# Router spread over two pipeline steps, biases folded into weights, VectorE's middle part reordered

**Profile.** One profiled execution on the slowest core, in us unless ns is written; L12 is line 12 of the kernel. 1 busy time (PEld: TensorE's weight loads), 2 busy tenths in 40 slices (PEclk: granted clock), 3 DMA queues, 4 the chain that ended last, 5 costly groups with the idle time before them and its releaser, 6 DMA issues. The chain is left out here.

```text
span 2080.1 us, 46413 instructions
## 1 busy us (share of the span) xinstructions
PE 1940.8 (93%) x14153; PEld 1796.4 (86%) x14154; DVE 1375.2 (66%) x4575; ACT 1253.7 (60%) x2743; POOL 961.6 (46%) x926
## 2 busy tenths in 40 slices
PE   2899999999999999999999999998599999999997
PEld 2789888889899888888889988986399999999997
DVE  5567787777777787777877778756755555433332
ACT  3566666656676666666666666644256656555564
POOL 2124443443445444444434544343344444677777
PEclk9899999999999999999999999998599999999999
DMA  5101112111121111111111111003343434677775
GB/s 152 31 21 42 42 42 63 55 50 42 43 65 60 43 42 42 64 59 45 42 43 67 57 42 42 32 32 112 93 124 122 130 120 134 135 125 127 125 129 73
DMA packets 125382, 151.38 MB, mean 73 GB/s; under 512 B 17986, under 2 KB 112752, under 8 KB 125171
## 3 DMA queue, kind: packets, MB, share of 16 engines
q1 hardware_dynamic: 84902, 79.92, 13.9%
q0 software_dynamic: 38720, 67.82, 13.4%
q10 hardware_dynamic: 1552, 1.09, 0.2%
HBM read 76.70 MB, written 74.15 MB: 73 GB/s over the span
## 5 line engine op out<-in xcount | busy, mean ns | idle before, releaser
L1161 POOL TENSOR_TENSOR rs<-vp,minus_half 128x4 f32<-128x4 f32 (+1 forms) x128 | 174.8, 1365 | 680.2 <-DVE vp L728 575.0
L1186 POOL DMA_INDIRECT routed<-pay,idx x248 | 240.7, 970 | 87.9 <-issue 87.9
L1221 POOL DMA_INDIRECT out<-ysb,isel x136 | 211.0, 1552 | 69.2 <-issue 52.7
L1114 DVE TENSOR_TENSOR hTl<-bank,hTh 128x512 fp32r<-128x512 f32 x136 | 94.1, 692 | 199.1 <-ACT hTh L663 199.1
L1218 POOL DMA_INDIRECT out<-ysb,isel x136 | 133.9, 985 | 172.4 <-DVE ysb L1124 147.6
L663 ACT ACTIVATE hTh<-bank 128x512 fp32r<-128x512 f32 x136 | 81.3, 598 | 218.3 <-PE bank L1469 218.3
L706 DVE SCALAR_TENSOR_TENSOR hl<-bank,hh 128x512 fp32r<-128x512 f32 x192 | 128.1, 680 | 123.4 <-ACT hh L480 121.4
L719 DVE BATCH_NORM_STATS2 st<-x 128x6 f32<-128x256 f32 x512 | 177.4, 408 | 3.0 <-DMA x<-in_x 1.7
L1249 PE MATMUL bank<-w1h,gTh 128*128 x544 | 166.4, 306 | 1.2 <-DVE gTl L1108 0.7
L1108 DVE SCALAR_TENSOR_TENSOR gTl<-bank,gTh 128x512 fp32r<-128x512 f32 x136 | 94.0, 691 | 98.1 <-ACT gTh L653 97.1
L1251 PE MATMUL bank<-w1h,gTl 128*128 x544 | 154.9, 285 | 0.0
(11 more groups left out here) (262 smaller groups left out, 6988.9 us busy)
## 6 DMA issues: line engine op xcount, KB each, us to landing
g<-routed SPq DMA_DIRECT2D x272, 130.5 KB, 2.3
adj<-in_adj SPq DMA_DIRECT2D x31, 512.0 KB, 4.7
x<-in_x SPq DMA_DIRECT2D x31, 512.0 KB, 4.0
out<-ysb,isel POOLq DMA_INDIRECT x272, 3.6
routed<-cst SPq DMA_DIRECT2D x32, 130.5 KB, 3.4
routed<-pay,idx POOLq DMA_INDIRECT x256, 3.9
w1l<-in_w SPq DMA_DIRECT2D x16, 256.0 KB, 6.2
adj<-in_adj ACTq DMA_DIRECT2D x1, 512.0 KB, 5.3
```

The costliest lines, as they stand in the source:

```text
L1114: V.tensor_tensor(hTl[v][:, :], ps[4 + v][:, :], hTh[v][:, :].bitcast(fp32), ALU.subtract).then_inc(hT_lo, 1)
L1161: G.tensor_tensor(rs[q][:, 0:cols], vp[q][:, 0:cols], minus_half[:, 0:cols], ALU.pow).then_inc(pow_ready[q], 1)
L1186: G.indirect_dma_start(out=routed[i], out_offset=bass.IndirectOffsetOnAxis(ap=idx[s][:, i, t:t + 1], axis=0), in_=pay[s][:, t, :], in_offs ...
L1221: G.indirect_dma_start(out=out, out_offset=at, in_=ysb[q][:, i, :], in_offset=None, bounds_check=TOK - 1, oob_is_err=False, compute_op=ALU ...
```

**Starting point.**

| what | value |
|---|---|
| median of 3 runs | 2082.61 us (2080.15 to 2085.09) |
| the profiled execution, its own time | 2082.34 us |
| its span in the profile | 2080.1 us |
| TensorE (PE) busy | 1940.8 us, 93% |
| VectorE (DVE) busy | 1375.2 us, 66% |
| ScalarE (ACT) busy | 1253.7 us, 60% |
| GpSimd (POOL) busy | 961.6 us, 46% |
| one step of the first stage, in its middle | about 43 us |

**Task.**

```python
# x, adj: 64 graphs of 256 nodes, 256 features, fp32
x = x + L0_gnn(layernorm(x), adj, W, b)
#   relu( (D^-1/2 adj D^-1/2) @ (xn @ W.T + b) )
x = x + L0_ffn(layernorm(x), ...)
#   shared MLP 256-256-128-256, plus 2 of 4 small experts 256-128-64-256,
#   chosen by softmax(x @ gW + gb); relu after the first and second layer
x = x + L1_gnn(layernorm(x), adj, W, b)
#   the same with self loops and a node mask
x = x + L1_ffn(layernorm(x), ...)
#   router picks 2 of 8 experts 256-256-256 with gelu, for every token
```

**Change tried.**

- The first products of the graph layers (T0, T1), S1, the four E1 and the gate product have their bias folded into the weights: 1.0 is added to the transposed activations when they are split (`high_lifted`, `low_lifted`), and TensorE computes, once, column sums of the weights minus the bias, which VectorE adds to the weights, scaled (`column_sums`, `fold`). S2 keeps its bias product.
- The router's pair k-3 is normalised and transposed in step k, and its logits, choices and positions follow in the next step (E_), so there are 36 steps for 35; the scatter buffers are four for two.
- The relu of a graph layer is written back to its bank by ScalarE, and the residual add is made by VectorE from the bank; before, GpSimd made it from SBUF.
- VectorE's list of a step is ordered anew, and ScalarE's and TensorE's with it; the output products of B (O1) are done graph by graph.
- The first step waits for the first weight matrix alone and the second for all the others; these are folded and split during the first step.

```diff
+B0 = {"g0": 0, "g1": D, "sb1": 2 * D, "gb": 3 * D, "eb1": 3 * D + E0, "sb2": 3 * D + E0 + E0 * EH1}
+FOLDED = B0["sb2"]
+B0_COLS = FOLDED + P
+LIFT = 1.0
...
+        BIAS_OF = {"g0": ("g0", D), "g1": ("g1", D), "sW1": ("sb1", D), "gW": ("gb", E0), "eW1": ("eb1", E0 * EH1)}
+
+        def fold_products(i):
+
+            for name, o in fold_places(i):
+                yield o, bias_row(*BIAS_OF[name]), [by_expert[:, :, k, :] if name == "eW1" else by_k(name)[:, k, :] for k in range(KD)]
...
-        STEPS = PAIRS + RING - 1
-        FIRST = RING
+        STEPS = PAIRS + RING
+        FIRST = RING + 1
...
+            def high_lifted(job, n, dst):
+
+                full(job, n)
+                nc.scalar.activation(dst, ps[BANK[job]][:, :], ACT.Copy, bias=LIFT).then_inc(hi_done[BANK[job]], 1)
...
-            def conv_out(job, n, dst, gph, d):
-
+            def conv_out(name, n, gph, d):
+
+                job = f"{name}g{gph}"
                 full(job, n)
                 for i in range(2):
+                    half = ps[BANK[job]][:, i * D:(i + 1) * D]
                     t = 2 * gph + i
-                    ins = nc.scalar.activation(dst[:, t, :], ps[BANK[job]][:, i * D:(i + 1) * D], ACT.Relu, scale=d[:, t:t + 1])
-                ins.then_inc(bank_free[BANK[job]], 1)
+                    ins = nc.scalar.activation(half, half, ACT.Relu, scale=d[:, t:t + 1])
+                ins.then_inc(conv_scaled[name], 1)
...
+            def split_high(i):
+
+                lo, hi = W0_SPLIT[i:i + 2]
+                if i < 3:
+                    act.wait_ge(folded, i + 1)
+                else:
+                    act.wait_ge(w_loaded, 8 * 16)
+                nc.scalar.activation(w0h[:, lo:hi], stage[:, lo:hi], ACT.Copy).then_inc(w_hi, 1)
+
...
+            def low_lifted(job, n, dst, hi):
+
+                dve.wait_ge(hi_done[BANK[job]], val(n, HI_USES[BANK[job]], HI_USE[job]))
+                V.scalar_tensor_tensor(out=dst, in0=ps[BANK[job]][:, :], scalar=LIFT, in1=hi, op0=ALU.add, op1=ALU.subtract)\
+                    .then_inc(bank_free[BANK[job]], 1)
...
+            def residual(n, name, q):
+
+                job = f"{name}g{q}"
+                dve.wait_ge(conv_scaled[name], val(n, 2, q + 1))
+                half = x[slot(n)][:, 2 * q:2 * q + 2, :].rearrange("p a b -> p (a b)")
+                V.tensor_tensor(half, half, ps[BANK[job]][:, :], ALU.add).then_inc(bank_free[BANK[job]], 1)
...
+            def fold(i):
+
+                dve.wait_ge(fold_sum, i + 1)
+                for ins in [V.scalar_tensor_tensor(out=w, in0=sums, scalar=1.0 / (LIFT * D), in1=w, op0=ALU.mult, op1=ALU.add)
+                            for w, sums in fold_views(i)]:
+                    pass
+                ins.then_inc(folded, 1)
...
+                chain = choices(b, e, B, E_) if B or E_ else iter(())
                 go = lambda: next(chain, None)
                 if k[1] == 0 and k[2] == 0:
                     lead_rows(a)
                     lead_adj(a)
+                if C_:
+                    stats(c, "2", x[slot(c)])
+                if B:
+                    for i in range(KD):
+                        low_lifted(f"xT1k{i}", b, xTlB[:, i, :], xThB[:, i, :].bitcast(fp32))
+                if D_:
+                    summed(d, "M1")
+                    stats(d, "3", x[slot(d)])
                 if A:
                     low_scaled("T0g0", a, TlA, ThA, 0, dsc[slot(a)][:, 0, :])
-                if B:
-                    for i in range(KD):
-                        low(f"xT1k{i}", b, xTlB[:, i, :], xThB[:, i, :].bitcast(fp32))
-                if C_:
-                    stats(c, "2", x[slot(c)])
+                go()
+                go()
                 if A:
                     low_scaled("T0g1", a, TlA, ThA, 1, dsc[slot(a)][:, 0, :])
-                if B:
-                    for m in range(2):
-                        low(f"S1m{m}", b, hl[:, m, :], hh[:, m, :].bitcast(fp32), ALU.max)
                 go()
                 go()
                 go()
+                if D_:
+                    row_scales(d)
+                go()
+                go()
+                if B:
+                    low("S1m0", b, hl[:, 0, :], hh[:, 0, :].bitcast(fp32), ALU.max)
+                go()
+                if B:
+                    low("S1m1", b, hl[:, 1, :], hh[:, 1, :].bitcast(fp32), ALU.max)
                 for i in range(KD):
                     if C_:
-                        low(f"xT2k{i}", c, xTlY[:, i, :], xThY[:, i, :].bitcast(fp32))
-                    go()
-                for i in range(2):
-                    if B:
-                        low(f"E1e{i}", b, hl[:, 2 + i, :], hh[:, 2 + i, :].bitcast(fp32), ALU.max)
-                    go()
+                        low_lifted(f"xT2k{i}", c, xTlY[:, i, :], xThY[:, i, :].bitcast(fp32))
+                for mark in chain:
+                    if mark == "gates":
+                        break
+                if B:
+                    low("E1e0", b, hl[:, 2, :], hh[:, 2, :].bitcast(fp32), ALU.max)
+                    low("E1e1", b, hl[:, 3, :], hh[:, 3, :].bitcast(fp32), ALU.max)
+                for _ in chain:
+                    pass
+                if B:
+                    low("S2", b, s2l[:, :], s2h[:, :].bitcast(fp32), ALU.max)
+                if C_:
+                    low_scaled("T1g0", c, TlY, ThY, 0, dsc[slot(c)][:, 1, :])
                 if starts(k):
                     dve.wait_ge(x_loaded[slot(nxt)], x_value(nxt))
                     stats(nxt, "0", x[slot(nxt)])
                     degree_factors(nxt)
-                if B:
-                    low("S2", b, s2l[:, :], s2h[:, :].bitcast(fp32), ALU.max)
-                go()
-                for q in range(2):
-                    if C_:
-                        low_scaled(f"T1g{q}", c, TlY, ThY, q, dsc[slot(c)][:, 1, :])
-                    go()
-                for i in range(2):
-                    if B:
-                        low(f"E1e{2 + i}", b, hl[:, i, :], hh[:, i, :].bitcast(fp32), ALU.max)
-                    go()
-                go()
-                for _ in chain:
-                    pass
+                if C_:
+                    low_scaled("T1g1", c, TlY, ThY, 1, dsc[slot(c)][:, 1, :])
+                if B:
+                    low("E1e2", b, hl[:, 0, :], hh[:, 0, :].bitcast(fp32), ALU.max)
+                    low("E1e3", b, hl[:, 1, :], hh[:, 1, :].bitcast(fp32), ALU.max)
                 if A:
-                    dve.wait_ge(x1_ready, val(a, 2, 2))
+                    for q in range(2):
+                        residual(a, "M0", q)
+                    summed(a, "M0")
                     stats(a, "1", x[slot(a)])
-                if starts(k):
-                    scales(nxt)
+                if k[1] == 0 and k[2] == 0:
+                    for i in range(1, 3):
+                        fold(i)
+                    other_biases()
+                    for i in range(1, 4):
+                        split_low(i)
+                    gate_weights()
                 if B:
                     for i in range(2):
                         job = f"G{i}"
...
+                if C_:
+                    for q in range(2):
+                        residual(c, "M1", q)
...
                 if starts(k):
                     lead_rows(nxt)
-                if C_:
-                    dve.wait_ge(x3_ready, val(c, 2, 2))
-                    stats(c, "3", x[slot(c)])
+                if B:
+                    gated_sum(b, 0)
                 if starts(k):
+                    scales(nxt)
                     lead_adj(nxt)
                 if B:
-                    for q in range(2):
-                        job = f"O1g{q}"
-                        dve.wait_ge(bank_full[BANK[job]], val(b, USES[BANK[job]], USE[job]))
-                        half = x[slot(b)][:, 2 * q:2 * q + 2, :].rearrange("p a b -> p (a b)")
-                        V.tensor_tensor(half, half, ps[BANK[job]][:, :], ALU.add).then_inc(bank_free[BANK[job]], 1)
+                    gated_sum(b, 1)
                     for q in range(2):
                         dve.wait_ge(bank_free[BANK[f"O1g{q}"]], val(b, USES[BANK[f"O1g{q}"]], USE[f"O1g{q}"] + 1))
...
+                a, c, d, e, sent, nxt = k, ago(k, 2), ago(k, 3), ago(k, 4), ago(k, 5), ago(k, -1)
                 if k[1] == 0 and k[2] == 0:
                     power(a, "0", 12)
-                if C_:
+                if active(c):
                     power(c, "2", T)
-                if active(e):
-                    send(e)
-                if A:
-                    residual(a, "M0", xnA, x1_ready)
+                if active(d):
+                    power(d, "3", T)
+                if active(sent):
+                    send(sent)
                 if starts(k):
                     power(nxt, "0", 12)
-                if A:
+                if active(a):
                     power(a, "1", T)
-                if C_:
```

(145 more changed lines are left out.)

258 lines of the change are left out of this document (136 added, 122 removed).

**Predicted.** TensorE was taken to bound the kernel where the change acts. From 2082.6 us, 75 for bias products and 10 for the start came off, 8 for waits and the pipeline's end were added: 2006 us, 8 times in 10 within 1985 to 2035.

**Outcome.** New time over old: 0.9761, so faster.

| | before | after |
|---|---|---|
| median (lowest to highest) | 2081.38 us (2078.58 to 2085.09) | 2032.58 us (2026.65 to 2038.45) |
| runs | 4 | 4 |
| ratio, 95% interval | | 0.9761 (0.9742 to 0.978) |

A forecast was written before the change was run, and what follows sets the result against it.

The forecast's parts named there:

- TensorE bounds the first stage: Middle of the first stage: TensorE sets the pace, busy 390 of 400 us, VectorE only 302; a step takes about 43 us.
- the distance to the next start: TensorE, each step: removed bias products cost 0.12 us (256 columns) or 0.23 us (512); 2.3 us a step, 75 us over 32.
- The wait for the gated values: TensorE waits 0.66 us a step for VectorE's gated values; the new order may take some or move it; nothing counted.
- 4 us of new waits: VectorE stays under TensorE, but its fixed order should bring some waits, counted as 4 us in all.
- Moving four adds to VectorE: Residual adds, each step: four at 0.68 us leave GpSimd, adding 2.7 us; VectorE reaches 35.2 of 40.7 us, 87%.
- The router's later step: Pipeline's end: the router's extra step only lengthens this chain of small operations, by about 4 us.
- The start: First 60 us, TensorE working 17.8: the first step now waits for one matrix alone, column sums fill idle time; 10 us gained.
- The risk that was named: Each step waits over 2.5 us twice for residual adds and row statistics; TensorE loses 5 us, kernel about 2160 us.

**Why the prediction was right in its direction and the gain smaller than forecast.**

Forecast were 2006 us, within 1985 to 2035; measured were 2032.6 us, near the slow end of that range. The forecast gain was 76 us, the measured one 49 us.

The main cause of the measured outcome: taking fourteen bias products out of each of TensorE's steps saves about 67 us, the freer start and the shorter waits some 23 us more, and 43 us of that are given back because the new order of TensorE's list puts the router's 16 narrow products directly ahead of the gate's 16. Behind these 3.5 us of products of 4 and 8 columns the granted clock falls to 1.2 GHz in every step that has both runs, and the next wide products start 0.43 us apart where they need 0.23. With that one block moved, so that 12 products of 256 columns (the second half of the first graph layer's) lie between, the kernel took 1989.4 us, with the clock at 0.99 to 1.00 in the middle where the changed kernel has 0.95 to 0.96. In the kernel before, with its router products joined to the gate's and nothing else changed, the part of the clock that was not granted, summed from 100 to 1300 us, rose from 3.4 to 73.4 us and the time to 2181.0 us; 1.0 us a step of that is a new wait.

Point by point:

- TensorE bounds the first stage: right. It was busy 390 of 400 us there and is busy 395 of 400 now.
- Bias products were said to cost the distance to the next start, 2.34 us a step, 75 us in all: right mechanism, a little too large. With all else equal and the clock up, putting fourteen products of that size back cost 2.12 us a step and 66.8 us in all; the other 0.2 us is a short delay of the products on the mask that the kernel without the fourteen has and the one with them nearly lacks.
- The wait for the gated values was counted as nothing gained: it is gone. TensorE waited 21.1 us between 400 and 1200 us before and 8.0 us after, 0.7 us less in a step, about 22 us over all. The forecast had 4 us of new waits instead; VectorE at 331 of 400 us did not hold TensorE up.
- Moving four adds to VectorE was put at 2.7 us a step and 87% of it: it was 2.0 us and 83%. Each add did take 0.68 us, but a comparison on VectorE that took 1.3 us on average before takes 0.23 us now that GpSimd makes no adds; and the step stayed longer than forecast (with the clock up, at 40.27 us a step, the share is 85%).
- The router's later step was put at 4 us at the end: 6.6 us were lost behind the product that last combines the experts' weights. From there TensorE waits for VectorE's mask (12.2 us in two pieces) and then for the rows that GpSimd has scattered (16.0 us), where before it waited 12.5 us for ScalarE's normalised rows and 12.7 us for VectorE's weights. In the four other kernels with the later router this end is 1.7 to 3.8 us longer than before, so the 4 us were near.
- The start was put at 10 us: 13.4 us were gained. TensorE's work in the first 60 us rose from 17.8 to 31.4 us.
- The step that failed: the sum took TensorE's clock as it was, 1.00, and the order of the change as neutral for it. The forecast saw neither that the router's products moved next to the gate's nor that a stretch of products of 8 columns can be followed by a fall as idle time can. It is a term of about 43 us that the sum did not have. That the time still came within the range is partly luck: without that term the kernel takes 1989.4 us, 17 us less than forecast, and the two errors offset each other; the measured time is 2.4 us inside the slow end.
- The risk that was named, a step that stalls on the residual adds and the statistics, did not come about: there is no such wait in the trace of after.

The parts are 67 us for the products, 23 us for the start, the order and the end, and 43 us given back, 47 us in all. They are differences along one chain of kernels, so that they add up is no proof; the 48.8 us measured differ from them only because the kernel before took 2081.4 us beside the changed kernel and 2077.1 and 2079.5 us beside the later ones. Each part is uncertain by some 4 us.

The 43 us can be followed within a step, on average from 400 to 1200 us. The wide products behind the gate's (the first of the shared MLP) take 4.45 us in the changed kernel and 2.95 us with the router's block moved, 1.50 us less; in one fall, eight products of 512 columns lose 8 x (0.43 - 0.23) = 1.6 us. The products on the mask then start 0.32 us behind the product ahead of them for 0.12 us, presumably because TensorE now comes to them before VectorE has the mask (a wait of 1.5 us in two pieces is listed there too): 0.20 us of the 1.50 are lost again. That leaves the 1.30 us by which a step became shorter.

What stays open: the runs moved narrow products, and none made them wider or fewer. That they do not keep the clock up because they have few columns is the reading that fits, and it is not tested apart from their other traits. Nor was the start, the later router or the move of the residual adds tested alone.

**What to carry to other kernels.**

When work on TensorE is taken out or its list is reordered, look at the granted clock by step, not only at busy time: a TensorE busy 99% of the time ran at half its clock for a twelfth of each step. Here it paid to keep narrow products (router logits, gates) apart, with wide ones between them and none right behind a wait; one block moved by 1.5 us of wide products was worth 43 us here, nearly as much as the whole change. And price a removed product by the distance between starts, not by its mean duration in the rows: 0.12 and 0.23 us foretold 2.34 us a step for 2.12 measured, where the means of 0.28 and 0.39 us would have foretold 4.6.

**What the runs showed of the hardware that was not expected.**

- The clock fell without any idle time of TensorE: behind 3.5 us of back-to-back products of 8 and 4 columns, which start 0.11 us apart, it went from 2.4 to 1.2 GHz for some 3.4 us (633.2 to 636.6 us in the step shown), in 27 places from 100 to 1300 us, 24 of them with no idle time in or just ahead of these products.
- The same 16 and 16 products with 1.5 us of wide ones between them left it up in all but three places of that stretch, and only one of the three stands behind narrow products, with 0.52 us of idle time ahead of them.
- Idle time and narrow products seem to add up: 1.7 us idle at the turn of the loop and 1.8 us of router products were followed by a fall. From 100 to 1300 us so was each of the five idle turns of the kernel with the router's products at the head of the step, but only two of the five where wide products stand there; and with 1.0 us idle ahead of all 32 narrow products over half of the falls lasted twice as long or longer.
- The first product of 512 columns behind the narrow ones starts its successor 0.31 us later for 0.23, at the full clock too (618.61 to 618.92 us). The same stands behind the transposes (0.32 us, from 641.13 us in the changed kernel), so it is no trait of narrow products alone.
- A comparison of 64 columns on VectorE took 1.2 us or more beside GpSimd's adds of 512 columns and 0.23 us without them.
